# A graph network on one core: the preparation rewritten, with part of its work moved into the filter and the table stage

## The chip, the core and the metric

The kernel runs on one core of one Trainium2 chip. Its time is the device time of one execution in microseconds. Before the change the median of three runs is 7135.0 us (7131.79 to 7145.11). TensorE does matrix products, VectorE (DVE) and ScalarE (ACT) elementwise work, GpSimd (POOL) elementwise work and the indirect transfers, SyncE (SP) issues most plain transfers.

## What is computed

A graph of 12500 nodes with 128 features and 212500 edges, sorted by destination, goes through two residual blocks:

```python
edge_index = jnp.stack([src, dst])
h = jnp.maximum(_layernorm(x, axis=-1), 0.0)
# filter: receiver is src, sender is dst
f = shifted_softplus(edge_attr @ W1 + b1) @ W2 + b2
x = x + segment_sum(h[dst] * f, src)
h = jnp.maximum(_layernorm(x, axis=-1), 0.0)
# two relational convolutions, 8 relations, 4 basis matrices
W = jnp.einsum('rb,bio->rio', comp, basis)
seg = dst * 8 + edge_type
agg = segment_sum(h[src], seg);  cnt = segment_sum(1, seg)
conv = einsum('nri,rio->no', agg / max(cnt, 1), W) + h @ root + bias
x = x + conv2(relu(conv1(h)))
```

## The kernel before

Edges are taken in groups of 512 (`GE`), 416 groups (`NG`), nodes in blocks of 128, 98 blocks (99 with a spare, `NBX`). The program is five blocks of code with a barrier between them, and each engine runs through its own list in order: `prepare`, `filter_layer`, `make_table`, and `convolve` twice.

`prepare` (lines 323 to 887) loads the ids as 104 rows of 2048 (`ids`), casts and splits them, turns them into columns (`dstcol`, `srccol`, `etcol`) over TensorE, stores them row-wise in `rows_dram`, finds the first node of each group (`group_spans`, `group_bases`, `group_blocks`, `group_masks`), and takes the moments of all 99 blocks of x (`moments`, `variance`, `scales`). It normalizes 11 chunks (`NEARLY`) of three blocks (`CB`) and writes each as three bf16 parts to `split_dram` (`split_chunks`, L660 and L667). It counts how many edges of the first 252 groups (`NA`) have their source in each block: `count_slabs` (L741) makes one-hots of 16 high and 8 low digits for eight slabs of 128 columns, and TensorE multiplies them (L594). GpSimd forms the relation weights of both layers, `wrel[0]` and `wrel[1]`, in pieces of 128 columns (L503, L505). At the end VectorE makes the fix units, the ranks within a partition (`same_partition`) and the bias parts (`biases`).

`filter_layer` runs groups 0 to 251 in `plain`: load the edges (L997), turn them (L1114), first layer (L1120), log1p in three ScalarE steps (L1234, L1239, L1244), `soften` (L1360), second layer (L1129), gather of the sender rows by one-hot products, `message` (L1364), and four indirect scatters to `msg_dram` on GpSimd (L1536). The places come from ranks (L1391, L1394, L1404, L1407). In steps 0 to 175 the other 22 chunks of x are normalized, one in eight steps (`CHUNK_STEPS`). Four buffers (`total`, `NTO`) lie between VectorE and GpSimd. Groups 252 to 415 run in `adding`, where GpSimd adds them to `acc_dram` (L1551).

`make_table` goes over the 98 blocks: SyncE and GpSimd load two partial sums each (L1717 is GpSimd's), VectorE reduces them (L1684, tile `added`), normalizes, TensorE makes eight products with `wrel[0]`, SyncE stores 512 KB per block. The convolutions gather rows of this table with GpSimd's indirect DMAs (L1907).

Where a helper named `chain` issues an instruction, the engine then waits for that instruction's own semaphore.

## Time and profile before

| | before |
|---|---|
| median of three runs | 7135.0 us |
| the profiled execution, time | 7149.41 us |
| its span, first to last instruction | 7147.6 us |
| mean granted TensorE clock | 0.728 |
| GpSimd busy | 5383.4 us (75%) |
| TensorE, VectorE, ScalarE busy | 4359.0, 3819.8, 2911.5 us |

The span has five parts: `prepare` to about 154 us, `plain` to about 1450, `adding` to about 2710, `make_table` to about 2940, the rest the two convolutions. A busy share over the whole span says little about a part, so each part is read by its own windows.

### The profile page before, as it was taken

Reading aid. Unit: us, or ns where it says so; the run is one execution under the profiler, and the core shown is the slowest. Engines: PE = TensorE matmul, PEld = TensorE weight load, DVE = VectorE, ACT = ScalarE, POOL = GpSimd, SP = SyncE. Lnnn points to the kernel's source line nnn. Section 1 sums busy time; section 2 is a strip of 40 time slices with the busy share of each in tenths; the row PEclk is TensorE's granted clock in tenths of the full one; section 3 lists DMA queues with packets and bytes.
Section 4 is the critical chain, followed back from the end, with each engine's and each line's share of the span. In section 5 each row is a group of like instructions: output and inputs, shape, how many; then the busy total and the mean of one; then the engine's idle time right before and its main releaser. Section 6 shows DMA issues by size and latency. Waiting matters only on the chain. (4 is left out here: it accounts for less than half of the span.)

```text
span 7147.6 us, 113836 instructions
## 1 busy us (share of the span) xinstructions
PE 4359.0 (61%) x28573; PEld 3531.3 (49%) x28573; DVE 3819.8 (53%) x11981; ACT 2911.5 (41%) x7788; POOL 5383.4 (75%) x5304
## 2 busy tenths in 40 slices
PE   2888888888888887645555555555444444444444
PEld 1666666667777773444444444444333333333333
DVE  8888888868777877645555555555211111111111
ACT  2666666654444446523333333333222222222222
POOL 6777777778888885577777777777677777777777
PEclk6999999999999998756666666666555555555555
DMA  3766666589998988634444443333222222222222
GB/s 107 188 183 182 181 181 162 149 173 190 188 189 186 192 166 273 209 89 104 106 106 106 105 105 105 106 105 103 67 55 56 56 56 56 56 56 56 56 56 54
DMA packets 688258, 879.21 MB, mean 123 GB/s; under 512 B 132110, under 2 KB 512426, under 8 KB 687277
## 3 DMA queue, kind: packets, MB, share of 16 engines
q1 hardware_dynamic: 446088, 530.23, 26.9%
q0 software_dynamic: 238864, 340.26, 21.9%
q8 instruction: 246, 4.03, 0.2%
q14 instruction: 426, 3.49, 0.2%
q10 hardware_dynamic: 2634, 1.21, 0.1%
HBM read 615.41 MB, written 255.76 MB: 122 GB/s over the span
## 5 line engine op out<-in xcount | busy, mean ns | idle before, releaser
L1907 POOL DMA_INDIRECT got<-table_dram,cidx x3322 | 3154.0, 949 | 1057.3 <-issue 996.9
L1956 PE MATMUL bank<-got,share 128*128 128x128 f32 x6656 | 1632.7, 422 | 1856.0 <-DMA got<-table_dram,cidx 1855.5
L1956 PEld LDWEIGHTS bank<-got,share 128*128 128x128 f32 x6656 | 1400.6, 311 | 2010.3 <-DMA got<-table_dram,cidx 2009.7
L1536 POOL DMA_INDIRECT msg_dram<-total,idx x1008 | 986.7, 979 | 335.3 <-issue 281.1
L2010 ACT ACTIVATE share<-cto_node,etcol 128x128 f32<-128x128 bf16 x3328 | 1071.1, 393 | 354.0 <-DVE cto_node L2101 318.4
L1551 POOL DMA_INDIRECT acc_dram<-total,idx x653 | 1035.7, 1586 | 206.5 <-issue 194.6
L2000 ACT ACTIVATE cidx<-srccol 128x4 int32<-128x4 f32 x832 | 169.5, 205 | 2395.2 <-PE bank L1956 2381.6
L303 DVE SCALAR_TENSOR_TENSOR xs<-bank,mask_hi,xs 128x128 f32 x416 | 146.2, 351 | 1690.0 <-PE bank L1956 1690.0
L1129 PEld LDWEIGHTS bank<-w,soft 128*128 128x128 f32 x3328 | 446.1, 195 | 56.7 <-issue 41.5
L1129 PE MATMUL bank<-w,soft 128*128 128x128 f32 x3328 | 447.1, 278 | 0.0
L1120 PE MATMUL bank<-edges_t,w 128*128 128x512 f32 x832 | 428.9, 597 | 2.4 <-DVE soft L1360 2.4
L1211 PE MATMUL bank<-unit,unit_hot 128*128 128x128 f32 x2464 | 311.8, 279 | 137.9 <-DVE xs L1427 137.9
L303 DVE SCALAR_TENSOR_TENSOR hacc<-bank,mask_hi,hacc 128x128 f32 x416 | 146.0, 351 | 417.4 <-PE bank L1956 379.3
L1211 PEld LDWEIGHTS bank<-unit,unit_hot 128*128 128x128 f32 x2464 | 287.0, 191 | 146.6 <-issue 146.5
L1145 PE MATMUL bank<-win,to_edge 128*128 128x128 bf16 x4992 | 354.3, 222 | 6.1 <-DVE total L1364 4.6
L2101 DVE TENSOR_TENSOR cto_node<-iota_c,local 128x512 bf16<-128x512 bf16 x832 | 349.8, 421 | 6.9 <-PEq L1757 5.0
L1360 DVE SCALAR_TENSOR_TENSOR soft<-bank,neg_b,log1p 128x512 f32<-128x512 f32 x416 | 310.5, 746 | 66.7 <-ACT log1p L1244 62.8
L1308 ACT ACTIVATE total<-bank 128x258 f32<-128x258 f32 x328 | 108.6, 383 | 556.3 <-DMA acc_dram<-total,idx 520.2
L1145 PEld LDWEIGHTS bank<-win,to_edge 128*128 128x128 bf16 x4992 | 329.4, 114 | 10.9 <-DVE total L1364 7.2
L1939 PE MATMUL bank<-cwin,cto_edge 128*128 128x24 bf16 x1664 | 124.7, 189 | 313.5 <-DVE cwin L2060 313.2
L1234 ACT ACTIVATE log1p<-bank,b1c 128x512 f32<-128x512 f32 x416 | 287.2, 690 | 60.4 <-PE bank L1120 59.5
L1228 ACT ACTIVATE edges_t<-bank 128x512 f32<-128x512 f32 x416 | 248.4, 597 | 146.1 <-PE bank L1114 144.2
(262 smaller groups left out, 7877.8 us busy)
## 6 DMA issues: line engine op xcount, KB each, us to landing
edges<-in_edge_attr SPq DMA_DIRECT2D x415, 256.0 KB
unit<-msg_dram SPq DMA_DIRECT2D x616, 129.0 KB
clow<-rows_dram SPq DMA_DIRECT2D x416, 128.0 KB
got<-table_dram,cidx POOLq DMA_INDIRECT x3322
table_dram<-made SPq DMA_DIRECT2D x98, 512.0 KB, 5.0
table_dram<-umade SPq DMA_DIRECT2D x98, 512.0 KB, 3.0
low<-rows_dram SPq DMA_DIRECT2D x164, 256.0 KB
win<-split_dram SPq DMA_DIRECT2D x416, 96.0 KB
```

What stands on the lines that cost most here:

```text
L303: nc.vector.scalar_tensor_tensor(to, window, mask[:, bass.ds(entry, 1)], to, ALU.mult, ALU.add).then_inc(s_sum, 1)
L1120: nc.tensor.matmul(bank_z[s.slot(2, 1) if two_banks else 0][:, :], g.w1[:, :], edges_t[s.slot(2, 1)][:, :], start=True, stop=True).then_in ...
L1129: ins = nc.tensor.matmul(bank_e[:, j * F:(j + 1) * F], soft[k][:, j * P:(j + 1) * P], g.w2[:, :], start=False, stop=True, skip_group_check ...
L1145: ins = nc.tensor.matmul(bank[:, j * F:(j + 1) * F], to_edge[k][:, :, j], win[s.slot(NE, 2)][:, part * F:(part + 1) * F], start=windows.ow ...
L1211: ins = nc.tensor.matmul(reduced[m], unit_hot[b.slot(2, lag)][:, m, k, :], unit[b.slot(NU, lag)][:, m, k, 0:F], start=k == 0, stop=k == UN ...
L1360: v.scalar_tensor_tensor(soft[k][:, :], bank_z[k if two_banks else 0][:, :], g.neg_b1[:, 0:1], log1p[k][:, :], ALU.max, ALU.add).then_inc( ...
L1536: pool.indirect_dma_start(g.msg_dram[:, :], bass.IndirectOffsetOnAxis(ap=idx[k][:, j:j + 1], axis=0), total[k][:, j, :], None).then_inc(s_ ...
L1551: pool.indirect_dma_start(g.acc_dram[j][:, :], bass.IndirectOffsetOnAxis(ap=idx[k][:, j:j + 1], axis=0), total[k][:, j, 0:F], None, comput ...
L1907: pool.indirect_dma_start(got[k][:, j, :], None, g.table_dram[which][:, :], bass.IndirectOffsetOnAxis(ap=idx[k][:, j:j + 1], axis=0)).then ...
L1956: ins = nc.tensor.matmul(window[k], share[k][:, j, :], got[ka][:, j, :], start=j == 0, stop=j == TG - 1)
L2010: ins = nc.scalar.activation(share[k][:, j, :], to_node[k][:, :, j], ACT.Copy, scale=g.etcol[:, bass.ds(s.at(share_lag) * TG + j, 1)])
L2101: v.tensor_tensor(to_node[s.slot(2, 2)][:, :, :], g.iota_c[:, :, :], g.local16[:, bass.ds(s.at(2) * TG, TG)].unsqueeze(1).to_broadcast([P, ...
```

## The change

The preparation is written anew. Three chunks (`NEARLY = 3`) are normalized in it instead of 11, and moments are taken of 12 blocks instead of 99; the other 30 chunks are normalized in steps 0 to 239 of the filter, and their moments are taken there (`late_moments`, `late_deviation`, `late_shift`). Most of x is loaded after the ids have been handled. Square root and reciprocal become a logarithm and an exponential. The histogram uses 13 high and 8 low digits in two slabs of 504 columns, each digit one comparison with a constant (`low_hots`, `high_hots`). Casts of 2048 columns go to ScalarE. The relation weights come in seven instructions of 1024 columns (`relation_term`), for the first layer in `prepare`, for the second in steps 2 to 8 of `make_table`. The bias parts go to GpSimd. The ranks within a partition, the residues and the fix units move to VectorE's list in `plain`. The first two edge tiles are loaded and turned in `prepare`, and the first goes through log1p there.

```diff
@@ prepare
-    slabs = [(c, min(SLAB, NTA - c)) for c in range(0, NTA, SLAB)]
+    HIGH = -(-NBX // LOW)
+    SLAB = NTA // 2
...
@@ GpSimd in prepare
-                for r in range(R):
-                    w = g.wrel[k][:, r * F:(r + 1) * F]
-                    for b in range(NBASIS):
-                        c = r * NBASIS + b
-                        chain(nc.gpsimd.tensor_scalar(scaled[:, :] if b else w, basis_sb[k][:, b, :], comp_sb[k][:, c:c + 1], None, ALU.mult))
-                        if b:
-                            chain(nc.gpsimd.tensor_tensor(w, w, scaled[:, :], ALU.add))
+            for step in range(2 * NBASIS - 1):
+                relation_term(nc, chain, g.wrel[0][:, :], scaled[:, :], basis_sb, comp_sb[:, :], step)
+def relation_term(nc, chain, wrel, scaled, basis_sb, comp_sb, step):
+    b = (step + 1) // 2
+    if step and step % 2 == 0:
+        chain(nc.gpsimd.tensor_tensor(wrel, wrel, scaled, ALU.add))
+    else:
+        chain(nc.gpsimd.tensor_tensor((scaled if step else wrel).rearrange("p (r f) -> p r f", f=F),
+                                      basis_sb[:, b, :].unsqueeze(1).to_broadcast([F, R, F]),
+                                      comp_sb.rearrange("p (r b) -> p r b", b=NBASIS)[:, :, b:b + 1].to_broadcast([F, R, F]), ALU.mult))
...
@@ ScalarE in prepare
+            act.wait_ge(s_made, MADE_SHIFTS)
+            first_part(0)
+            first_part(1)
+            act.wait_ge(s_ids[2], 16 * PIECES)
+            nc.scalar.activation(type_f, type_i, ACT.Copy).then_inc(s_cast, 1)
+            act.wait_ge(s_made, MADE_HIGH_BITS)
+            nc.scalar.activation(parts[:, 0, :], src_i, ACT.Copy).then_inc(s_cast, 1)
...
+            act.wait_ge(so.s_tr, 1)
+            nc.scalar.activation(so.edges_t[0][:, :], bank_t[:, :], ACT.Copy).then_inc(so.s_trc, 1)
...
+            nc.scalar.activation(so.log1p[:, :], so.log1p[:, :], ACT.Ln, bias=1.0).then_inc(so.s_ln, 1)
...
@@ VectorE in prepare
+            def low_hots(n):
+                for d in range(LOW):
+                    v.tensor_scalar(one_lo[:, :, d, :], digit_i[:, n * SLAB:(n + 1) * SLAB].rearrange("p (b c) -> p b c", c=LOW), float(d), None, ALU.is_equal)
+            def high_hots(n):
+                for d in range(HIGH):
+                    ins = v.tensor_scalar(one_hi[:, d, :], block_i[:, n * SLAB:(n + 1) * SLAB], float(d), None, ALU.is_equal)
+                ins.then_inc(s_binned, 1)
...
@@ VectorE in the filter
+            def late_moments(m):
+                at = (m + g.NEARLY) * CB
+                if m == 1:
+                    dve.wait_ge(so.s_rest, 16 * (REST + 1))
+                for b in range(CB):
+                    ins = v.bn_stats(late_bn[:, b, :], g.xs[:, at + b, :])
+                ins.then_inc(s_late, 1)
+                dve.wait_ge(s_late, m * 3 - 2)
+                for b in range(CB):
+                    ins = v.bn_aggr(late_norm[:, b, :], late_bn[:, b, :])
+                ins.then_inc(s_late, 1)
...
                 def chunk_step(s):
                     step(s)
+                    if s.c == 1:
+                        same_partition(chain)
...
+                    if s.slot(CHUNK_STEPS, 0) == 4 and s.use(CHUNK_STEPS, 0) + 1 < g.NLATE:
+                        late_moments(s.use(CHUNK_STEPS, 0) + 1)
+                    if s.slot(CHUNK_STEPS, 0) == 6 and s.use(CHUNK_STEPS, 0) + 1 < g.NLATE:
+                        late_shift(s.use(CHUNK_STEPS, 0) + 1)
@@ make_table, GpSimd
             def step(s):
+                if s.c == 2:
+                    pool.wait_ge(s_basis, 32)
+                if 2 <= s.c < 2 * NBASIS + 1:
+                    relation_term(nc, chain, g.wrel[1][:, :], scaled[:, :], basis_sb, comp_sb[:, :], s.c - 2)
```

GpSimd's list at the start of its arithmetic in `prepare`, before (`ids` pieces and iotas lie ahead; `p_weights` is the landing of the weights):

```order
L493 IOTA unit_row 128x504
L503 TENSOR_SCALAR wrel<-basis_sb,comp_sb 128x128 [waits p_weights]
L503 TENSOR_SCALAR scaled<-basis_sb,comp_sb 128x128 [waits p_wrel]
L505 TENSOR_TENSOR wrel<-wrel,scaled 128x128 [waits p_wrel]
L503 TENSOR_SCALAR scaled<-basis_sb,comp_sb 128x128 [waits p_wrel]
```

and after:

```order
L510 IOTA unit_row 128x504
L514 MEMSET neglog 128x128 [waits p_weights]
L515 TENSOR_SCALAR neglog<-neglog,b1c 128x128 [waits p_pool]
L516 TENSOR_SCALAR neg_b<-b1c 128x1
L339 TENSOR_TENSOR wrel<-basis_sb,comp_sb 128x1024 [waits p_pool]
L339 TENSOR_TENSOR scaled<-basis_sb,comp_sb 128x1024 [waits p_pool]
L337 TENSOR_TENSOR wrel<-wrel,scaled 128x1024 [waits p_pool]
```

The 112 instructions of 128 columns became seven of 1024, followed by the bias parts.

GpSimd's list at the start of `make_table`, before (`sums` are the partial sums that it loads, `t_added` is VectorE's reduction):

```order
L1717 DMA sums_0<-acc_dram 128x128 x8
L1717 DMA sums_0<-acc_dram 128x128 [waits t_added_0]
L1717 DMA sums_0<-acc_dram 128x128
L1717 DMA sums_0<-acc_dram 128x128 [waits t_added_0]
L1717 DMA sums_0<-acc_dram 128x128
```

and after:

```order
L1776 DMA sums_0<-acc_dram 128x128 x4
L339 TENSOR_TENSOR wrel<-basis_sb,comp_sb 128x1024 [waits t_basis_0]
L1776 DMA sums_0<-acc_dram 128x128 [waits t_wrel_0]
L1776 DMA sums_0<-acc_dram 128x128
L339 TENSOR_TENSOR scaled<-basis_sb,comp_sb 128x1024
L1776 DMA sums_0<-acc_dram 128x128 [waits t_wrel_0]
L1776 DMA sums_0<-acc_dram 128x128
L337 TENSOR_TENSOR wrel<-wrel,scaled 128x1024
L1776 DMA sums_0<-acc_dram 128x128 [waits t_added_0,t_wrel_0]
```

The loads of blocks 2 to 8 now each have a wide instruction ahead of them, the first of which waits for the basis.

VectorE's list from the filter's barrier to its third step, after (`same` holds the one-hots and ranks, `unit` is scratch here):

```order
L1421 TENSOR_TENSOR same<-iota_c,src_blk 128x396
L1333 SCALAR_TENSOR_TENSOR soft<-bank,neg_b,log1p 128x512 [waits f_ln]
L1365 COPY unit<-src_blk 128x126x4
L1366 TENSOR_SCALAR unit<-src_blk 128x126x4 [waits f_chain]
L1367 MEMSET within 128x2 [waits f_chain]
L1368 TENSOR_TENSOR within<-unit 128x1007 [waits f_chain]
L1370 TENSOR_TENSOR unit<-unit 128x1006 [waits f_chain]
L1371 TENSOR_TENSOR within<-within,unit 128x1006 [waits f_chain]
L1370 TENSOR_TENSOR unit<-unit 128x1005 [waits f_chain]
L1371 TENSOR_TENSOR within<-within,unit 128x1005 [waits f_chain]
L1398 TENSOR_TENSOR unit<-unit 128x384 [waits f_chunk_act,f_chain]
L1314 TENSOR_SCALAR to_edge<-low,want 128x512 [waits f_rows0]
```

Before, `same_partition` stood in `prepare`; here it stands between the first `soft` and the first one-hots.

## Rows read from the trace of the kernel before

**Rows 1.** The page's costliest groups: count, busy us, mean ns, idle us before them.
```profile
L1907 POOL DMA_INDIRECT got<-table_dram,cidx x3322 | 3154.0, 949 | 1057.3 <-issue 996.9
...
L1536 POOL DMA_INDIRECT msg_dram<-total,idx x1008 | 986.7, 979 | 335.3 <-issue 281.1
...
L1551 POOL DMA_INDIRECT acc_dram<-total,idx x653 | 1035.7, 1586 | 206.5 <-issue 194.6
```

**Rows 2.** Windows, the preparation: busy us of PE, PEld, DVE, ACT, POOL; PEclk, DMA, GB/s.
```profile
0.00:154.60 154.60, 22.77 (x197) 20.10 (x197) 135.76 (x307) 35.77 (x72) 101.59 (x125) 0.60 0.37 97
```

**Rows 3.** GpSimd's waits over the span: us in total, times, longest.
```profile
POOL msg_dram L1536 <- issue: 281.1, 922, 0.3
...
POOL sums L1717 <- DVE added L1684: 105.0, 91, 2.9
...
POOL msg_dram L1536 <- DVE total L1364: 38.4, 34, 28.3
```

**Rows 4.** Timeline, VectorE's first work on the ids: start, us, idle before.
```profile
15.39 1.23 DVE L638 TENSOR_SCALAR spare<-ids 104x2048 int32<-104x2048 int32 x1 [6.97 <-DMA ids<-in_dst]
```

**Rows 5.** Groups by shape in the first 155 us: busy us, mean ns, idle.
```profile
L646 DVE BATCH_NORM_STATS2 bn<-xs 128x6 f32<-128x128 f32 x99 | 19.4, 276 | 0.0
L741 DVE TENSOR_TENSOR ids<-iota_c,ids 128x2048 bf16<-128x2048 bf16 x7 | 16.6, 2370 | 0.1
...
L544 ACT ACTIVATE split<-rest 128x384 bf16<-128x384 f32 x11 | 5.6, 510 | 0.7 <-DVE rest L667 0.7
L627 DVE CAST ids<-ids 104x2048 f32<-104x2048 int32 x3 | 3.7, 1223 | 0.1
...
L632 DVE TENSOR_REDUCE span<-ids 104x4 f32<-104x2048 f32 x1 | 2.3, 2277 | 0.0
...
L759 DVE TENSOR_SCALAR spare<-unit_row,end 128x504 bf16<-128x504 int32 x1 | 0.5, 482 | 0.0
```

**Rows 6.** GpSimd by shape in the first 155 us, and two timeline rows.
```profile
L503 POOL TENSOR_SCALAR scaled<-basis_sb,comp_sb 128x128 f32<-128x128 f32 x48 | 55.1, 1147 | 4.6
L505 POOL TENSOR_TENSOR wrel<-wrel,scaled 128x128 f32<-128x128 f32 x48 | 27.6, 575 | 4.0
...
L493 POOL IOTA unit_row<- 128x504 int32 x1 | 0.5, 538 | 0.0
...
L490 POOL IOTA bin_i<- 128x128 int32 x1 | 0.2, 225 | 0.0
...
99.33 8.78 POOL L503 TENSOR_SCALAR scaled<-basis_sb,comp_sb 128x128 f32<-128x128 f32 x1
...
111.38 0.45 POOL L505 TENSOR_TENSOR wrel<-wrel,scaled 128x128 f32<-128x128 f32 x1
```

**Rows 7.** Timeline, from the preparation's last VectorE instruction to the first scatter.
```profile
154.01 0.19 DVE L841 COPY bias<-bpart 1x128 bf16<-1x128 bf16 x1
...
166.02 0.75 DVE L1360 SCALAR_TENSOR_TENSOR soft<-bank,neg_b,log1p 128x512 f32<-128x512 f32 x1 [9.85 <-ACT log1p L1244]
...
171.37 1.18 POOL L1536 DMA_INDIRECT msg_dram<-total,idx  x1 [28.32 <-DVE total L1364]
```

**Rows 8.** Timeline of VectorE in the plain part, and a wait of 300:1300.
```profile
1009.24 0.34 DVE L1341 TENSOR_SCALAR to_edge<-low,want 128x512 bf16<-128x512 bf16 x1
...
1013.47 0.34 DVE L1341 TENSOR_SCALAR to_edge<-low,want 128x512 bf16<-128x512 bf16 x1
...
1018.74 0.56 DVE L1371 TENSOR_TENSOR unit<-unit 128x384 f32<-128x384 f32 x1
...
DVE idx L1407 <- ACT total L1278: 87.5, 83, 3.3
```

**Rows 9.** The table stage: two timeline rows and one window (columns as rows 2).
```profile
2712.94 6.35 POOL L1717 DMA_DIRECT2D sums<-acc_dram  x10 [5.67 <-POOLq L907]
...
2732.44 1.04 DVE L1684 TENSOR_REDUCE added<-sums 128x128 f32<-128x512 f32 x1
...
2750.00:2900.00 150.00, 141.38 (x465) 73.49 (x464) 131.78 (x467) 124.40 (x333) 70.52 (x133) 1.00 1.00 351
```

More of the change, by code:

```diff
@@ new lines, in _, with count_slab @@
+            joint, totals, ends = g.bank[5][0:LOW * LOW, 0:BINS], g.bank[5][0:BINS, P:P + 1], g.bank[5][:, P + 1:P + 2]
+            def count_slab(n):
+                pe.wait_ge(s_binned, n + 1)
+                for c in range(0, SLAB, LOW):
+                    ins = nc.tensor.matmul(joint, one_lo[:, c // LOW, :, :].rearrange("p d c -> p (d c)"), one_hi[:, :, c:c + LOW],
+                                           start=n == 0 and c == 0, stop=n == 1 and c == SLAB - LOW)
+                ins.then_inc(s_counted, 1)
@@ L636, in dst_parts @@
-            def dst_parts():
-                dve.wait_ge(s_ids[0], 16 * PIECES)
-                chain(v.tensor_scalar(idt, ids[0], 7, None, ALU.arith_shift_right))
-                chain(v.tensor_copy(parts[:, 0, :], idt))
-                chain(v.tensor_scalar(idt, ids[0], P - 1, None, ALU.bitwise_and))
-                v.tensor_copy(parts[:, 1, :], idt).then_inc(s_parts, 1)
-            def moments(k):
-                dve.wait_ge(s_x[k], 32 if k == 2 else 16)
-                for b in range(bounds[k], bounds[k + 1]):
-                    v.bn_stats(bn[:, b, :], g.xs[:, b, :]).then_inc(s_bn, 1)
@@ new lines, in _ @@
+            dve.wait_ge(s_iota, 9)
+            chain(v.tensor_copy(first, first_i))
+            chain(v.tensor_copy(done, done_i[:, :]))
+            chain(v.tensor_copy(ready, ready_i))
+            dve.wait_ge(s_ids[1], 16 * PIECES)
+            v.tensor_copy(work, src_i).then_inc(s_float, 1)
+            dve.wait_ge(s_ids[0], 16 * PIECES)
+            by_group = dst_i.rearrange("q (s e) -> q s e", s=4)
+            chain(v.tensor_reduce(span[:, 0, :], by_group, AX_X, ALU.min))
+            chain(v.tensor_reduce(span[:, 1, :], by_group, AX_X, ALU.max))
@@ new lines, in _ @@
+            chain(v.scalar_tensor_tensor(last[WIDE:QP, :], dst_i[WIDE:QP, EQ - GE:], float(PAD_DST), dst_i[WIDE:QP, EQ - GE:], ALU.is_lt, ALU.mult))
+            v.tensor_reduce(span[WIDE:QP, 1, 3:4], last[WIDE:QP, :], AX_X, ALU.max).then_inc(s_span, 1)
+            dve.wait_ge(s_cast, CAST_SRC16)
+            v.tensor_scalar(src_i, dst_i, P - 1, None, ALU.bitwise_and).then_inc(s_made, 1)
+            dve.wait_ge(s_col_tr, SRC * 4 + 4)
+            v.tensor_copy(work, dst_i).then_inc(s_float, 1)
@@ new lines, in _ @@
+            chain(v.tensor_copy(g.ctl[:, :], fits[:, :]))
+            chain(v.tensor_scalar(off_f[:, :], off_f[:, :], g.part[:, 0:1], 1.0 / P, ALU.add, ALU.mult))
+            chain(v.scalar_tensor_tensor(off_f[:, :], off_f[:, :], 1.0, off_f[:, :], ALU.is_ge, ALU.subtract))
+            chain(v.tensor_scalar(g.want[:, :], off_f[:, :], -float(P), None, ALU.mult))
+            dve.wait_ge(s_counted, COUNTED_SLAB1)
+            some = slice(0, LOW * LOW)
+            by_high = by_bin[some, 0:BINS].rearrange("p (d c) -> p d c", c=LOW)
@@ L1516, in other_program @@
             def other_program():
+                chain = Chain(dve, s_chain)
+                residues(chain)
+                chain(v.tensor_scalar(g.neg_nid[:, :], g.base_f[:, :], g.part[:, 0:1], -1.0, ALU.add, ALU.mult))
+                for m in range(1, g.NLATE):
+                    late_moments(m)
+                    late_shift(m)
                 chunk_remainder(0)
```

848 lines of the change are left out of this document (422 added, 426 removed).

## The prediction

> **What bounds the kernel now.** I read the costliest groups first [rows 1], then the windows [rows 2], then GpSimd's own waits [rows 3]. GpSimd issues three kinds of indirect DMA, 1008 + 653 + 3322 of them, each 0.95 to 1.59 us long, and before nearly each it stands 0.30 us on "issue". In the filter's first part that makes a step of four scatters, 4 x (0.979 + 0.28) = 5.0 us. Its waits for anything but issue are small there: 38.4 us in all for the message, of which 28.3 us is the very first one [rows 3]. So from its first scatter at 171.37 us to the end the kernel runs at GpSimd's pace, with two exceptions: the table stage between filter and convolutions, where GpSimd waits 105.0 us for VectorE [rows 3] and the DMA share is 1.00 at 351 GB/s [rows 9], and all that lies ahead of the first scatter.
>
> That head is the preparation: 154.2 us, VectorE busy for 135.8 of 154.6 us, TensorE in 22.8, ScalarE in 35.8 [rows 2]. VectorE bounds it. GpSimd is busy for 101.6 us beside it, but its last relation term ends before VectorE does, so it isn't the bound. After the last VectorE instruction of the preparation (starts at 154.01, takes 0.19) the first scatter comes 17.2 us later [rows 7].
>
> **The new preparation, step by step, on VectorE.** The old order has 307 VectorE instructions there. One-input work on integers or floats takes 1.22 us for 2048 columns and 0.48 for 504 [rows 5], so 0.48 ns a column (the fast pace) and 0.24 us fixed. A reduction of 2048 takes 2.28, the slow pace of about 1 ns a column. This prices most of the new list.
> 1. Until the source ids have landed. Before, VectorE starts on the destination ids at 15.39 us after 6.97 us of idle time [rows 4]. The queue then holds the whole of x, 6.4 MB. Now only 12 of 98 blocks of x are queued ahead, but ids are still 2.5 MB. I take 14.5 us; the constants (some 35 small ones, 0.15 to 0.5 us) fit in ahead of it.
> 2. Two reductions of 2048 columns at 2.28, three casts or masks of 2048 at 1.22, three passes over 1008 at 0.72 by the fast pace, small ones 1.1: 4.6 + 3.7 + 2.2 + 1.1 = 11.6, to 26.
> 3. 12 moments instead of 99 (0.276 each, overlapping: 99 are 19.4 busy, so 2.4), five variance steps 1.2, a mask 1.2, shifts 0.9: to 32.
> 4. Here VectorE waits for ScalarE, which now has four casts of 2048 columns. A ScalarE cast of 384 columns takes 0.51 [rows 5]; 2048 lie between VectorE's 1.2 and 5.3 x 0.51 = 2.7, and I take 1.9. ScalarE gets the scales at 31.7, then makes two first parts (three relus and such a cast each, some 1.8 us), then two wide casts: 31.7 + 3.6 + 3.8 = 39.
> 5. The digit comparisons: 21 instructions of 504 columns per slab, two slabs. The nearest row is 0.48 us for the same shape with a pointer operand; with a constant and back to back I take 0.40, so 8.4 a slab. Before, the seven full slabs of high digits alone were 16.6 us [rows 5], against 17 now for both digits of all slabs. With the five splitting steps of 0.6 between: to 50, group bases 4.2, the second slab 8.2: 62. Group blocks and masks 5.7: 68.
> 6. The tail goes over TensorE: 63 matmuls of the second slab, two turned edge tiles, the first layer (about 1.9, at the half clock; rows 2 have 0.60 as this stretch's mean), and then three exchanges with VectorE for the histogram: 10 us, to 78.
>
> Each of these seams is a semaphore, and GpSimd works beside it. The 64 + 48 small instructions for both layers' relation weights become 7 wide ones of 1024 columns, for the first layer only. The trace shows no such width. A 128-column add costs GpSimd 0.575 on average, 0.45 where nothing disturbs it [rows 6]: eight times 0.45 is 3.6 us, an upper end; the slope between its iotas of 128 and 504 columns (0.225 and 0.538, so 0.83 ns a column) gives 0.45 + 0.75 = 1.2, a lower end. I take the middle, 2.4 us. Seven are 17 us and hidden behind VectorE.
>
> But not free: while VectorE ran comparisons without a gap, one scaled term took GpSimd 8.78 us, where their mean is 1.15 [rows 6]. If each keeps the other out, a GpSimd instruction of 2.4 us can hold VectorE up as well, in the worst case seven times, 17 us. I take half of it, 8 us: the preparation ends at 86. It saves 154 - 86 = **68 us**. Its ends: 76 (nobody held up) and 108 (rival B).
>
> The Trainium skill (SBUF — State Buffer, section "SBUF: two separate sides") says that VectorE in a two-port mode and GpSimd take their shared ports as an exclusive lock for the whole instruction, and the loser blocks. The row of 8.78 us agrees for GpSimd as the loser. By that rule longer GpSimd instructions make each hold-up of VectorE longer: with all seven held, the sum would be 9 us worse, at 51; with none, 8 better. The skill's GPSIMD Engine Reference (section 3.1) has 4497 ns for an add of 2048 columns, which halved would be an estimate of 2.25 us for one of 1024; no row here shows it.
>
> **The start of the filter.** The two first edge tiles are loaded, turned and taken through log1p (the first) ahead of the barrier. In the trace VectorE sits idle for 9.85 us until that log1p, at 166.02 [rows 7]. This wait goes; what is late next is VectorE itself, since the same-partition chain (eight instructions on 504 or 1007 columns, at the slow pace up to 1.2 us each, some 6.5 us) now stands between its first soft and the first one-hots. I count 2.4 us to the end of that soft, 6.5 chain, 0.6 remainder, 3.5 for hot, ranks and place, 0.8 message: 13.8 us in place of 17.2. That saves **3 us**; ends 0 and 7.
>
> **The 30 late chunks in place of 22, and the moments in the steps.** VectorE's step is 1013.47 - 1009.24 = 4.23 us where nothing holds it [rows 8], so 33.9 for eight steps. A chunk adds two subtractions of 0.56 [rows 8]: 35.0. The late moments add three statistics (up to 0.28 each), three aggregations, a shift and a semaphore round, 1.8 us: 36.8, against GpSimd's 8 x 5.07 = 40.6. VectorE's wait for the scatter-paced total, 87.5 us in 1000 us [rows 8], is that slack. So the eight more chunk periods, residues and fix units cost **nothing** as long as GpSimd covers them; the x blocks that are loaded later have 25 us of a nearly idle DMA behind them.
>
> **The table stage pays.** The second layer's 7 wide instructions now stand in GpSimd's order in front of the loads of blocks 2 to 8, the first of them behind a wait for the basis. Before, those loads were issued 0.53 us apart up to the fourth block, and VectorE reduced block 8 at 2732.44, 19.5 us after GpSimd's first load at 2712.94 [rows 9]. Now: basis at 4 us, then 2.4 + 1.06 for each block: block 8's loads are out at 4 + 7 x 3.5 = 28.5, landed and reduced at 31. The rest of the stage is bound by DMA (share 1.00 [rows 9]) and gives nothing back. Loss 31 - 19.5 = 11.5, say **11 us**; with 1.2 us each it is 3, with 3.6 each 20.
>
> **Sum.** 68 + 3 - 11 = 60 us. The profiled execution took 7149.4 us (span 7147.6 and 1.8 around it), so it would be 7089; the median of the runs shown, 7135.0, lies 14.4 below that execution, and carries the same difference: 7135 - 60 = **7075 us**, 0.84% faster.
>
> **Rivals.**
> *A, more is hidden than I think.* The wide instructions cost 1.2 us and hold nobody up: preparation ends at 76, table stage loses 3: 78 + 3 - 3 = 78, so 7057. For it: VectorE waits at step 4 anyway. Against: the 8.78 us row.
> *B, the comparisons lose the two-column pace and the lock bites fully.* The low digits are written in pieces of 8 columns with gaps. 504 columns at the slow pace are 0.48 + 0.24 = 0.72: 42 x 0.32 = 13 us more, and 9 more of hold-up: the preparation ends at 108. With the table stage at 20: 46 + 3 - 20 = 29, so 7106. For it: no row has this pattern. Against: the one-input rows go at the fast pace.
> *C, slower.* Late moments make a ring: VectorE's moments, ScalarE's two roots, VectorE's shift, within three steps. If both engines wait in it, VectorE becomes the bound of 240 steps. It decides when the new work in eight steps passes 40.6 - 35.0 = 5.6 us. Slower by 0.2% needs 60 + 14 = 74 us over 30 periods, so 2.5 us beyond that, 8.1 in all where I count 1.8. At 9 us: 30 x 3.4 = 102, so 7135 - 60 + 102 = 7177. Against: ScalarE and VectorE both run ahead of GpSimd by four buffers.
> *D, the same ring at about 7.6 us gives the gain back:* 30 x 2.0 = 60, so 7135.
>
> **Chances.** What a measurement here can tell from no change is about 0.2%, 14 us. Forecast 0.60, A 0.15, B 0.16, C 0.05, D 0.04. The range leaves out most of C and D and the outer ends of A and B: 7050 to 7105. Faster 0.91, within 0.2% 0.04, slower 0.05.
>
> **What would show it.** The first scatter should come near 100 us instead of 171.37, VectorE's last instruction of the preparation near 86. The relation rows of GpSimd should have a mean of about 2.4 us; in the preparation VectorE rows that fall on them should be stretched. The scatter's step should still be 5.07 us over all 252 steps, with "issue" as what ends the idle time, and VectorE's wait for the total smaller but there. The table stage should be about 11 us longer from GpSimd's first load to its first gather, with block 8 reduced near 31 us. From the first gather on nothing should differ. The forecast is wrong if the preparation ends beyond 100 us, or GpSimd's idle time in the filter gets a releaser other than issue.

## The result, and where the time went

The changed kernel takes 7107.87 us (7102.22 to 7110.84, five runs) against 7135.0 (7131.79 to 7145.11, five runs now): the ratio is 0.996, 95% interval 0.9949 to 0.9972. A later comparison gave 7102.54 against 7135.27, ratio 0.9954 (0.9941 to 0.9968). It is faster, but by 27 to 33 us where 60 were forecast, and 7107.87 lies outside the range of 7050 to 7105.

The page of the changed kernel, its groups that answer to [rows 1] (count, busy us, mean ns, idle us before them):

```profile
L1968 POOL DMA_INDIRECT got<-table_dram,cidx x3322 | 3170.6, 954 | 1056.4 <-issue 998.3
...
L1584 POOL DMA_INDIRECT msg_dram<-total,idx x1008 | 989.7, 982 | 329.6 <-issue 273.8
...
L1599 POOL DMA_INDIRECT acc_dram<-total,idx x653 | 1042.1, 1596 | 207.1 <-issue 197.4
```

The gathers take 954 ns each where they took 949, and the scatter-adds 1596 for 1586. Neither was touched by the change. The preparation as one window (it now ends at 83.9 us), answering to [rows 2]:

```profile
0.00:83.90 83.90, 23.61 (x209) 20.73 (x209) 67.31 (x145) 37.46 (x48) 32.36 (x32) 0.95 0.60 153
```

VectorE has 145 instructions there instead of 307, and 67.3 us of work instead of 135.8. GpSimd's waits are much what they were [rows 3]. Of these lines the first and the last are the filter's: the scatter's issue, and its wait for VectorE, of which the very first one is 22.6. The two between are the table stage's and the convolutions':

```profile
POOL msg_dram L1584 <- issue: 273.8, 898, 0.3
...
POOL sums L1776 <- DVE added L1737: 96.3, 83, 3.3
POOL got L1968 <- ACT cidx L2061: 58.1, 47, 22.6
POOL msg_dram L1584 <- DVE total L1337: 35.1, 42, 22.6
```

Since the first profile of the kernel before was a long one (7149.4 with a median of 7135.0), I profiled both kernels again, on one chip. Their stages, each read off GpSimd's timeline from its first to its last DMA of a kind (us):

| stage | before, again | after, again | gain | forecast |
|---|---|---|---|---|
| to the first scatter | 172.06 | 100.10 | 72.0 | 71 |
| scatters, 252 groups | 1289.3 | 1290.7 | -1.4 | 0 |
| seam, then scatter-adds | 7.5 + 1233.4 | 8.5 + 1240.0 | -7.6 | 0 |
| first partial sum to first gather | 234.0 | 240.8 | -6.8 | -11 |
| first gather to the end | 4189.8 | 4214.8 | **-25.0** | 0 |
| whole span | 7131.7 | 7100.5 | 31.2 | 60 |

So the preparation did what was forecast, and the loss is where nothing was expected: in the two convolutions, whose gathers the change does not touch. The same groups of the two repeats, the kernel before and then the changed one:

```profile
L1907 POOL DMA_INDIRECT got<-table_dram,cidx x3322 | 3146.0, 947 | 1055.4 <-issue 1002.0 <-ACT cidx L2000 53.4
```

```profile
L1968 POOL DMA_INDIRECT got<-table_dram,cidx x3322 | 3171.5, 955 | 1056.0 <-issue 1001.1 <-ACT cidx L2061 54.9
```

All 25.5 us are busy time of GpSimd, 8 ns on every gather; the idle time is the same within 0.6 us. The times from one gather's start to the next are 1.24 to 1.26 us nearly always; their mean without the few long ones (those within 0.025 us of the tenth percentile, some 3200 of 3321) is what the experiments call the gather floor: 1.2485 before and 1.2559 after. In the first pair it was 1.2511 and 1.2561.

The new list at work in the preparation, changed kernel, timeline (start, us):

```profile
15.11 1.23 DVE L726 CAST ids<-ids 104x2048 f32<-104x2048 int32 x1 [3.25 <-DMA ids<-in_src]
...
20.88 2.25 DVE L732 SCALAR_TENSOR_TENSOR split<-ids 8x512 f32<-8x512 int32 x1
...
24.98 3.21 POOL L337 TENSOR_TENSOR wrel<-wrel,scaled 128x1024 f32<-128x1024 f32 x1
25.90 3.37 DVE L738 CAST ids<-ids 104x2048 f32<-104x2048 int32 x1
...
28.27 3.37 POOL L339 TENSOR_TENSOR scaled<-basis_sb,comp_sb 128x1024 f32<-128x1024 f32 x1
...
29.20 0.67 DVE L741 CAST block_i<-srccol 128x1008 int32<-128x1008 f32 x1
...
81.60 0.48 DVE L829 TENSOR_SCALAR wrel<-unit_row,end 128x504 bf16<-128x504 int32 x1
...
98.91 1.21 POOL L1584 DMA_INDIRECT msg_dram<-total,idx  x1 [22.57 <-DVE total L1337]
```

VectorE's cast of 2048 columns takes 1.23 us with GpSimd idle and 3.37 beside a wide term. The wide terms are stretched too: this sum takes 3.21 us and this product 3.37, where they take 2.36 and 1.91 undisturbed. VectorE's last instruction of the preparation starts at 81.60, the filter's first at 83.94, the first scatter comes at 98.91.

### The profile page after: what moved, and what is told of

Same layout as the page of the kernel before. It is cut to its first block and busy times, and to the rows that moved or that the text cites. A ratio compares the mean times of both kernels' runs of the same rounds, so it can differ in the third digit from the quotient of the medians.

```text
span 7108.6 us, 113941 instructions
## 1 busy us (share of the span) xinstructions
PE 4364.8 (61%) x28575; PEld 3529.9 (50%) x28575; DVE 3803.4 (54%) x12059; ACT 2941.2 (41%) x7857; POOL 5353.9 (75%) x5218
## 5 line engine op out<-in xcount | busy, mean ns | idle before, releaser
L1599 POOL DMA_INDIRECT acc_dram<-total,idx x653 | 1042.1, 1596 | 207.1 <-issue 197.4
```

Of the source, the lines that this page charges most:

```text
L1599: pool.indirect_dma_start(g.acc_dram[j][:, :], bass.IndirectOffsetOnAxis(ap=idx[k][:, j:j + 1], axis=0), total[k][:, j, 0:F], None, comput ...
```

## The experiments

The stages of all kernels, read from their profiles (one execution of each; the floor of the scatter-adds is worked out as that of the gathers). "Convolutions" is the time from the first gather to the end, and falls into four levels: 4190 and 4200 without, 4215 and 4226 with slow gathers. The second of each pair, about 10 us higher, goes with the execution and not with the kernel, since the kernel before shows both: the floor of the filter's scatters is then 1.2656 and not 1.2630 us too. In terms_tail it lies between, at 1.2648, with 1.2581 for the gathers.

| kernel | median us | first scatter | scatter-adds: floor | sums to gather | gather floor | convolutions |
|---|---|---|---|---|---|---|
| before | 7135.0 | 171.4 | 1.8579 | 235.1 | 1.2511 | 4199.6 |
| before_again | 7133.3 | 172.1 | 1.8572 | 234.0 | 1.2485 | 4189.8 |
| after | 7107.9 | 98.9 | 1.8627 | 243.1 | 1.2561 | 4215.1 |
| after_again | 7102.5 | 100.1 | 1.8624 | 240.8 | 1.2559 | 4214.8 |
| table_prep | 7072.8 | 108.3 | 1.8567 | 234.1 | 1.2484 | 4190.4 |
| no_custom | 7102.7 | 100.8 | 1.8625 | 240.2 | 1.2561 | 4216.3 |
| touch | 7117.6 | 99.3 | 1.8631 | 240.9 | 1.2590 | 4225.9 |
| pad8 | 7114.2 | 100.1 | 1.8621 | 241.7 | 1.2559 | 4214.8 |
| before_terms_late | 7176.6 | 165.5 | 1.8581 | 241.1 | 1.2590 | 4225.8 |
| no_terms | 7104.0 | 91.0 | 1.8573 | 241.9 | 1.2589 | 4225.9 |
| before_one_memset | 7142.6 | 171.0 | 1.8572 | 232.9 | 1.2484 | 4190.0 |
| loads_late | 7072.1 | 106.6 | 1.8560 | 234.4 | 1.2484 | 4189.7 |
| pad1 | 7096.5 | 98.5 | 1.8623 | 240.3 | 1.2559 | 4214.2 |
| terms_tail | 7110.0 | 100.2 | 1.8630 | 242.4 | 1.2581 | 4223.2 |
| before_one_mult | 7158.0 | 172.6 | 1.8572 | 234.0 | 1.2559 | 4214.7 |
| before_one_add | 7166.3 | 170.5 | 1.8573 | 237.6 | 1.2560 | 4216.8 |
| terms_twice | 7109.1 | 100.1 | 1.8621 | 248.7 | 1.2559 | 4215.2 |
| no_late_terms | 7068.7 | 100.5 | 1.8564 | 234.9 | 1.2485 | 4190.2 |
| before_small_add | 7161.2 | 171.5 | 1.8604 | 232.5 | 1.2559 | 4214.7 |
| before_add_last | 7137.3 | 172.2 | 1.8621 | 234.6 | 1.2484 | 4190.8 |

The kernels were compared in groups, each with its own runs of the kernel before, whose medians were 7135.3, 7146.8, 7141.3, 7130.8 and 7133.0; so the ratios in the text count, not differences between rows. The medians of no_terms, loads_late, pad1, before_one_mult, before_one_add, terms_twice and no_late_terms, and the 7130.8, are single runs, for which there is no interval.

### Is it the kernel or the run, and which part of the change?

**before_again** and **after_again**: no edit.

> The kernel before, once more, as a control for two questions. The floor of the start-to-start time of GpSimd's gathers was 1.2511 us in the profile of before and 1.2561 us in that of after, 3322 of them, so 16.6 us. Theory K (the floor belongs to the kernel, by where its code lies or by what instructions it holds): 1.251 again, within 0.001. Theory E (it belongs to the execution, the program's loading or the chip): it moves by several thousandths. The ratio to the kernel before should be 1.000, and how far it is off tells what a ratio of these comparisons can mean.

> The changed kernel once more. Theory K (the gather floor belongs to the kernel): 1.256 us again, and 7108 us. Theory E (it belongs to the execution): another floor, and with a floor of 1.251 the profiled execution would be some 16 us shorter, 7094. The stretches that the change does touch should repeat under both: first scatter 98.9, from first partial-sum load to first gather 243.1 us.

Ratio 0.9999 (0.999 to 1.0008) and 0.9954 (0.9941 to 0.9968). The floor of after repeated within 0.0002; that of before moved by 0.0026, since its first run was of the higher level. Between the two kernels 0.0074 stay, 3321 times: 25 us. It belongs to the kernel. It also lasts: the first half of the gathers of after_again has a floor of 1.2560, the second 1.2559.

**table_prep**: the second layer's terms go back to the preparation.

```diff
@@ prepare, GpSimd, behind the first layer's terms
+            pool.wait_ge(s_weights2, 32)
+            for step in range(2 * NBASIS - 1):
+                relation_term(nc, chain, g.wrel[1][:, :], scaled[:, :], basis_sb2, comp_sb2[:, :], step)
@@ make_table, GpSimd
-                if s.c == 2:
-                    pool.wait_ge(s_basis, 32)
-                if 2 <= s.c < 2 * NBASIS + 1:
-                    relation_term(nc, chain, g.wrel[1][:, :], scaled[:, :], basis_sb, comp_sb[:, :], s.c - 2)
```

> The changed kernel with the seven wide relation terms of the second layer back in the preparation, behind those of the first on GpSimd; its weights are loaded on ScalarE's queue there. GpSimd stood idle for 27.5 us in the new preparation, and seven terms take about 16 us. Theory T (the terms in front of the loads lengthen the table stage, and hide in the preparation): from the first partial-sum load to the first gather 235 us instead of 243.1, the first scatter within 3 us of 98.9, so 7100, ratio to the changed kernel 0.9989. Rival U (they only move: wide terms hold VectorE up in the preparation, and it pays): first scatter at 105 to 107 us, table stage 235, total 7108. Rival V (the table stage is bound by DMA anyway and its 8 us are due to something else, such as slower transfers after a changed acc layout): stage stays at 243, total 7108 or more.

Ratio to before 0.9913 (0.99 to 0.9927), median 7072.8, 30 us under the changed kernel in the same comparison; no theory had that. By stages of the profiles: preparation 8.2 us longer (rival U is right on that), table stage 6.7 shorter (so T is right on this and V falls), scatter-adds 6.4 shorter, and the convolutions 24.4 shorter. Its gathers:

```profile
L1971 POOL DMA_INDIRECT got<-table_dram,cidx x3322 | 3147.6, 947 | 1055.8 <-issue 999.6 <-ACT cidx L2064 56.2
```

947 ns again. Of the versions that leave nothing out it is, with loads_late, the fastest, and it beats both kernels.

**no_custom**: the other way to write three instructions of VectorE.

```diff
-            chain(v.tensor_tensor_reduce(out=blk_f[:, :], in0=done, in1=blk_f[:, :], scale=1.0, scalar=-float(NG),
-                                         op0=ALU.subtract, op1=ALU.max, accum_out=widest[:, 2:3]))
+            chain(v.tensor_tensor(blk_f[:, :], done, blk_f[:, :], ALU.subtract))
+            chain(v.reduce_max(widest[:, 2:3], blk_f[:, :], AX_X))
```

> The changed kernel with its three combined subtract-and-maximum instructions on VectorE (which the kernel before did not have in this form) each written as a subtraction and a reduction; three short instructions more, all in the preparation, some 1.5 us. Theory X (a program that holds such an instruction runs GpSimd's indirect transfers 5 ns slower each): the gather floor goes back to 1.251 us, total 7108 + 1.5 - 20 = 7090. Rival (it has nothing to do with it): floor as in the changed kernel's own repeat, total 7108 to 7110.

Theory X falls: 1.2561 us, ratio 0.9956 (0.9943 to 0.997).

**before_terms_late**: that one part alone, in the kernel before (in `prepare` the loop over layers runs over the first only, and `make_table` gets what the changed kernel has).

```diff
-            for k in range(2):
+            for k in range(1):
                 for r in range(R):
@@ make_table, GpSimd
+                if 2 <= s.c < 2 * NBASIS + 1:
+                    relation_term(nc, chain, g.wrel[1][:, :], scaled[:, :], basis_sb, comp_sb[:, :], s.c - 2)
```

> The kernel before with this one part of the change: the second layer's relation terms are taken out of the preparation, and made by seven wide instructions ahead of the loads of blocks 2 to 8 in the table stage, their weights loaded there. Preparation: GpSimd wasn't its bound, so the first scatter stays within 3 us of 171. Both theories: table stage 241 to 243 us instead of 234. Theory O: with first use after the filter, gather floor 1.256 and scatter-add floor 1.862 us, so in all 7135 + 7 + 25 + 4 = 7171, slower by 0.5%. Theory L: any floor, most likely that of before, 1.248, and 7142.

Ratio 1.0043 (1.0026 to 1.006): 30 us slower, with the preparation 6.5 us *shorter* than in the repeat of before (more than the 3 allowed; half as many small terms beside VectorE) and the table stage 7.0 longer. Its convolutions take 4225.8 us, 26.2 more than the 4199.6 of before, both with the higher level. So the convolutions' loss comes with this part, in both kernels.

### What in that part?

**touch** (two 32-byte reads early) and **pad8** (GpSimd's code moved by eight):

```diff
@@ touch, ScalarE in prepare
+            act.dma_start(touch[0:1, 0:8], comp[1][0:2, :].rearrange("(a r) b -> a (r b)", a=1)).then_inc(s_weights, 16)
+            act.dma_start(touch[0:1, 8:16], basis[1][0, 0:1, 0:8]).then_inc(s_weights, 16)
@@ pad8, GpSimd in prepare
+            for k in range(8):
+                chain(nc.gpsimd.memset(pad[:, :], 0.0))
```

> The changed kernel, with two reads of 32 bytes each from the second layer's comp and basis on ScalarE's queue in the preparation; all else stands, the seven late terms in the table stage too. The one thing it changes besides is that these two DRAM tensors are first used before the filter and not after it, so that acc_dram and the tables take the same places in the program's table of tensors as in the kernel before. Theory O (the order in which DRAM tensors are first used sets the cost of each scatter-add and gather): gather floor 1.248, scatter-add floor 1.857 us, so 3322 x 0.0077 + 653 x 0.0056 = 29 us less, 7073. Rival (it is something in where GpSimd's instructions lie): 1.256 and 1.862 us, 7103.

> The changed kernel with eight memsets of 16 columns more on GpSimd in the preparation, where it is idle: from there on each of its instructions stands eight places later, and its first scatter stands 58th as in the version with the terms in the preparation. The order of first use stays. Theory O: floors as in the changed kernel, 1.256 and 1.862 us, 7103 us. Theory L (the place of GpSimd's code sets the cost): 1.248 and 1.857 us, 7073.

Both theories fall: ratios 0.9956 (0.9939 to 0.9973) and 0.9958 (0.9944 to 0.9972), floors slow in both.

**before_one_memset**, **loads_late** and **pad1**:

```diff
@@ before_one_memset, GpSimd in make_table
+                if s.c == 2:
+                    nc.gpsimd.memset(pad[:, :], 0.0)
@@ loads_late: table_prep, SyncE in make_table
+            sp.dma_start(comp_sb[:, :], comp.rearrange("r b -> (r b)").partition_broadcast(P)).then_inc(s_basis, 16)
+            sp.dma_start(basis_sb[:, :, :], basis.rearrange("b i o -> i b o")).then_inc(s_basis, 16)
@@ pad1, GpSimd in prepare
+            chain(nc.gpsimd.memset(pad[:, :], 0.0))
```

> The kernel before with one GpSimd instruction more, a memset of 16 columns on one partition between the loads of blocks 1 and 2 in the table stage. Moving the second layer's terms there, alone, cost the kernel before 30 us, nearly all of it in the convolutions, where each gather took 1.2590 us in place of 1.2485 to 1.2511. Theory G (any arithmetic instruction of GpSimd in the table stage, among its DMAs, leaves it with slower gathers): floor 1.256 to 1.259 us, total + 25, ratio 1.0035. Theory W (it takes the terms themselves, by their form or their count): floor 1.2485 or 1.2511, ratio 1.000. Theory S (it is SyncE's two loads of comp and basis in the table stage): the same as W.

> The version with all 14 terms in the preparation, 7073 us, with SyncE's two loads of the second layer's comp and basis put back at the head of the table stage, where nothing uses what they bring. Theory S (the loads set the floor): gather floor 1.256 or 1.259 us, 7098. Theories G and W: 1.2484 or 1.2510 us, 7073.

> The changed kernel with one memset of 16 columns more on GpSimd in the preparation, so that all that follows on it stands one place later, an odd number where the eight of the earlier run were even. In the changed kernel every second scatter-add took about 0.01 us longer, and none of the kernels without or with twice the seven wide terms shows that. Theory P (a matter of odd and even places): the scatter-add floor falls to 1.857 us, or rises, and the gather floor may move too. Otherwise 1.8625 and 1.256 or 1.259 us.

Theory G falls (ratio 1.0002, 0.9992 to 1.0011), theory S falls (a single run, floor 1.2484), and so does P: every second scatter-add stayed longer after a shift by one. By how much was put too high in the expectation: 0.004 us and not 0.01 (means of the floor by place in after_again, 1.8638 for the first and third of four, 1.8601 and 1.8604 for the others; 1.8636, 1.8641, 1.8599 and 1.8600 in pad1). What is left is the terms themselves.

**before_one_mult**, **before_one_add**, **terms_twice**, **no_late_terms**:

```diff
@@ before_one_mult, GpSimd in make_table, s.c == 2
+                    nc.gpsimd.tensor_tensor(spare[:, :].rearrange("p (r f) -> p r f", f=F),
+                                            g.wrel[1][:, 0:F].unsqueeze(1).to_broadcast([F, R, F]),
+                                            g.wrel[1][:, F:F + R].rearrange("p (r b) -> p r b", b=1).to_broadcast([F, R, F]), ALU.mult)
@@ before_one_add, the same place
+                    nc.gpsimd.tensor_tensor(spare[:, :], g.wrel[1][:, :], g.wrel[1][:, :], ALU.add)
@@ terms_twice, GpSimd in make_table, after the last load
+            for k in range(2 * NBASIS - 1):
+                relation_term(nc, chain, g.wrel[1][:, :], scaled[:, :], basis_sb, comp_sb[:, :], k)
@@ no_late_terms
-                    relation_term(nc, chain, g.wrel[1][:, :], scaled[:, :], basis_sb, comp_sb[:, :], s.c - 2)
+                    chain(nc.gpsimd.memset(g.wrel[1][:, :], 0.0))
```

> The kernel before with one wide product on GpSimd in the table stage, of the form of the relation terms (both inputs spread by a stride of zero, 1024 columns, into a spare tile), between the loads of blocks 1 and 2. Theory F (this form of instruction sets the state): gather floor 1.256 or 1.259 us, 7160. Theory N (it takes several): 1.2485 or 1.2511, 7135.

> The same with one plain sum of 1024 columns in place of the product. If the second input from SBUF is what matters and not the stride of zero, 1.256 or 1.259 us and 7160. Theory F: 1.2485 or 1.2511 and 7135.

> The changed kernel with the seven terms of the second layer made once more behind GpSimd's last load of partial sums (the same values again). Theory E (a matter of count: 14 in a row in the preparation left all fast, 7 did not): gather floor 1.2485 or 1.2511 us, scatter-add floor still 1.8625 with every second one longer. Theory F, or any without a count: 1.256 or 1.259.

> The changed kernel without the second layer's terms (their tile is filled with zeros by one instruction in the table stage, so the second convolution lacks its relations). Theory F: the seven terms of the preparation have left the scatter-adds slow, and they leave the gathers slow as well, 1.256 or 1.259 us. If only terms between GpSimd's DMAs of the same stage count: 1.2485 or 1.2511. The table stage: 235 us if the terms ahead of the loads cost the 7 us.

One wide instruction is enough, of either form: 1.2559 and 1.2560, 7158.0 and 7166.3 in single runs beside one of 7130.8. So not the stride of zero, and not a count (terms_twice stays slow). Without the late terms the gathers are fast although the preparation's seven terms ran, so theory F as I had put it (the form sets a state, wherever it runs) falls too. The memset in that kernel is not what makes them fast, since table_prep has none and is as fast.

**before_small_add** and **before_add_last**: the smallest such instruction, ahead of the gathers and behind them.

```diff
@@ before_small_add: the memset of before_one_memset replaced
-                    nc.gpsimd.memset(pad[:, :], 0.0)
+                    nc.gpsimd.tensor_tensor(pad[:, :], g.wrel[1][0:1, 0:16], g.wrel[1][0:1, 0:16], ALU.add)
@@ before_add_last, GpSimd in convolve, after its last gather
+            if which == 1:
+                nc.gpsimd.tensor_tensor(pad[:, :], g.wrel[1][0:1, 0:16], g.wrel[1][0:1, 0:16], ALU.add)
```

> The kernel before with one GpSimd sum of two inputs, 16 columns on one partition, in the very place and size of the memset of before_one_memset (ratio 1.0002). One such sum of 1024 columns made the gathers slow. Theory F2 (any instruction with two inputs there is enough, whatever its size): gather floor 1.256 or 1.259 us, 7141 + 25 = 7166, ratio 1.0035. Rival (it is the size, or the length of some 2 us): 1.2485 or 1.2511, ratio 1.000.

> The kernel before with the same small sum behind GpSimd's last gather of the second convolution, so after all that it could slow. Theory R (a state that running it leaves): nothing changes, gather floor 1.2485 or 1.2511, ratio 1.000. Theory B (that it stands in the program at all, in a stage after the preparation, is enough): 1.256 or 1.259 us, ratio 1.0035.

Ratio 1.0042 (1.0025 to 1.0059) and 1.0005 (0.9995 to 1.0015). The memset and the sum in the table stage, each from its own kernel's timeline, and then each kernel's group of gathers:

```profile
2710.89 0.10 POOL L1716 MEMSET pad<- 1x16 f32 x1
```

```profile
2709.44 0.23 POOL L1716 TENSOR_TENSOR pad<-wrel 1x16 f32<-1x16 f32 x1
```

```profile
L1910 POOL DMA_INDIRECT got<-table_dram,cidx x3322 | 3146.7, 947 | 1055.3 <-issue 1002.0 <-ACT cidx L2003 53.3
```

```profile
L1910 POOL DMA_INDIRECT got<-table_dram,cidx x3322 | 3170.0, 954 | 1056.3 <-issue 1003.8 <-ACT cidx L2003 52.5
```

Two programs that differ in this one instruction; the one with two inputs takes 0.13 us longer itself and 23.3 us longer in the 3322 gathers. Behind the last gather it does nothing to them:

```profile
7124.90 0.94 POOL L1908 DMA_INDIRECT got<-table_dram,cidx  x1 [0.30 <-issue]
7125.87 0.20 POOL L1913 TENSOR_TENSOR pad_c<-wrel 1x16 f32<-1x16 f32 x1
```

So the trigger is shown: one sum or product on GpSimd in the table stage, ahead of the gathers, at either size tried (1x16 or 128x1024). What property of it counts is narrowed down less: all that was tried there has two inputs, and the memset has none. A copy or another instruction with one input was not tried, so "it reads SBUF at all" is a rival to "it has two inputs". How it acts is open. That it leaves a state behind, which lasts over both convolutions, fits the gathers if what runs in the preparation doesn't count: there 48 sums (before), seven terms (no_late_terms) and fourteen (table_prep) leave them fast. Why the table stage differs was not tried.

The scatter-adds follow no rule that I can name. They run before the table stage, yet were slow in before_add_last (1.8621), where all that was added stands after them, and fast in no_late_terms (1.8564), where all that was taken away stood after them. But such instructions also stand behind them in before_terms_late, no_terms, before_one_mult and before_one_add, and there they are fast (1.8572 to 1.8581), and in before_small_add they are between (1.8604).

### The other terms: hold-ups and the table stage

**no_terms**: without the preparation's seven terms.

```diff
-            for step in range(2 * NBASIS - 1):
-                relation_term(nc, chain, g.wrel[0][:, :], scaled[:, :], basis_sb, comp_sb[:, :], step)
+            chain(nc.gpsimd.memset(g.wrel[0][:, :], 0.0))
```

> The changed kernel with the seven relation terms of the first layer in the preparation left out (their tile is filled with zeros by one instruction, so the first convolution lacks its relations). It shows what these wide GpSimd instructions cost VectorE. The prediction put 8 us of hold-up on them. If they hold VectorE up: the first scatter comes 5 to 8 us earlier, at 92 to 94, and VectorE's casts of 2048 columns take 1.23 us each. If they don't, since VectorE waits elsewhere in that stretch anyway: 98 to 99 us.

A single run. The first scatter comes at 91.0, 8 to 9 us earlier. The same instructions of VectorE as above, now alone:

```profile
21.81 0.69 DVE L731 SCALAR_TENSOR_TENSOR split<-ids 8x512 f32<-8x512 int32 x1
22.54 0.68 DVE L732 TENSOR_REDUCE span<-split 8x1 f32<-8x512 f32 x1
23.25 1.23 DVE L735 TENSOR_SCALAR ids<-ids 104x2048 int32<-104x2048 int32 x1
24.39 1.22 DVE L737 CAST ids<-ids 104x2048 f32<-104x2048 int32 x1
```

0.69 for 2.25, 1.22 for 3.37. With seven more terms there (table_prep and loads_late) the first scatter comes 6.5 to 8.2 us later than in after_again.

**terms_tail**: the late terms behind the last load.

```diff
-                if 2 <= s.c < 2 * NBASIS + 1:
-                    relation_term(nc, chain, g.wrel[1][:, :], scaled[:, :], basis_sb, comp_sb[:, :], s.c - 2)
             blocks(pool, step)
+            for k in range(2 * NBASIS - 1):
+                relation_term(nc, chain, g.wrel[1][:, :], scaled[:, :], basis_sb, comp_sb[:, :], k)
```

> The changed kernel with the second layer's seven terms behind GpSimd's last load of partial sums in the table stage, not ahead of blocks 2 to 8. From that last load to the first gather were 21.9 us in the changed kernel, and seven terms take about 15, so they should hide. Table stage (first load to first gather): 235 to 236 us instead of 241 to 243 if the terms ahead of the loads cost it, 241 or more if the barrier now waits for them. The gathers: theories G and W expect 1.256 or 1.259 us as in the changed kernel, or, if only what stands between GpSimd's DMAs matters, 1.2485. So 7096 with slow gathers, 7071 with fast ones.

Ratio 0.9953 (0.9937 to 0.997), and the stage is 242.4, so nothing is won. Its timeline on GpSimd:

```profile
2861.61 1.06 POOL L1772 DMA_DIRECT2D sums<-acc_dram  x2 [1.15 <-DVE added L1737]
2862.74 1.91 POOL L339 TENSOR_TENSOR wrel<-basis_sb,comp_sb 128x1024 f32<-128x1024 f32 x1
...
2875.55 2.34 POOL L337 TENSOR_TENSOR wrel<-wrel,scaled 128x1024 f32<-128x1024 f32 x1
2892.26 1.04 POOL L1967 DMA_INDIRECT got<-table_dram,cidx  x1 [14.38 <-ACT cidx L2060]
```

The last load comes 212.8 us after the first one instead of 218.5: the terms ahead of the loads did cost 5.7. But 14.4 of the 22 us that I took for cover lie behind the last term and the barrier, which the terms now hold up: the first gather is 29.6 us behind the last load instead of 22.3.

In the changed kernel itself, block 8 (the ninth reduction) and the terms in front of its load:

```profile
2674.77 2.37 POOL L337 TENSOR_TENSOR wrel<-wrel,scaled 128x1024 f32<-128x1024 f32 x1
2677.43 2.66 POOL L1776 DMA_DIRECT2D sums<-acc_dram  x5 [0.29 <-POOL wrel L337]
```

```profile
2680.22 1.05 DVE L1737 TENSOR_REDUCE added<-sums 128x128 f32<-128x512 f32 x1 [0.34 <-DMA sums<-acc_dram]
```

## Why the prediction was wrong, point by point

**What bounds the kernel** was read rightly: GpSimd's issue from the first scatter on, VectorE before it. The same reading says what a floor that moves is worth: 3322 gathers times 7.5 ns.

**The preparation** came as forecast: 83.9 us for 86 (its last VectorE instruction ends at 82.1), first scatter 98.91 for 99.8, a gain of 72.5 for 71 in the first pair. Of its parts, the hold-up by wide GpSimd terms was put at 8 us and is 8 to 9. The wide terms cost 1.91 (product) to 2.36 us (sum) undisturbed, where 2.4 were taken for all, and 2.6 to 2.75 on average beside VectorE. ScalarE's casts of 2048 columns take 1.91 and 1.89 for the 1.9 taken. Six of VectorE's instructions beside the terms are stretched, by 0.9 to 2.2 us each and 9.9 us together (the cast and the mask over 2048 columns, L738 and L736, two integer steps over 1008 columns, and two short instructions with two inputs). The rest of what VectorE does there is not: the reductions (0.68 us over 512 columns, as without the terms), the 12 statistics (0.273 us each for 0.276), and the cast of 1008 columns at 29.20 (0.67), beside a wide term that itself takes 3.37. So the worst case of 17 us did not come, though VectorE was not idle from 20.9 us to the end of the terms at 39.2. The rule of the Trainium skill that was weighed (SBUF — State Buffer, section "SBUF: two separate sides", an exclusive lock for the whole instruction) agrees with the stretched casts and masks; the 9 us more that it would give with all seven held up did not come. In the table stage, too, the sums over 512 columns stay at 1.01 to 1.06 us beside the terms (1.04 alone), while the sums of 128 columns with two inputs (L1743) take 1.55 to 2.24 for 0.28. The first layer in the tail, put at about 1.9 us at the half clock, took 1.02; the granted clock of 70 to 84 us was 0.74.

**The start of the filter** took 15.0 us from its first instruction (83.9) to 98.91, where the kernel before took 16.7 (154.70 to 171.37), so 1.7 were saved for 3. From VectorE's last instruction of the preparation, from which the 13.8 and the 17.2 were counted, it is 16.8 (82.1 to 98.91): 1.8 us of it VectorE is idle, since ScalarE's last copies hold up the barrier. What the preparation saved more (72.1 for 68, counted to the same instruction) made up for that.

**Late chunks and moments at no cost**: 1.4 us over 252 steps, with the scatter's issue still what ends the idle time. Right; rivals C and D did not happen.

**The table stage** was put at 11 lost, and 6.8 to 8.0 were. Block 8 was reduced at 29.8 us behind the first load, forecast 31, where it had been 19.5: so 10.3 us came in, and the term that was off is "gives nothing back", by 2 to 4 us.

**"From the first gather on nothing should differ"** is the step that failed: a term put at nothing, without a row or a reason. It differs by 25.0 us. The scatter-adds, which the prediction also put at nothing, differ by 6.6; 3.4 of that are 653 times 5.2 ns, and the rest, a few longer ones, varies as much between kernels with the same floor (1235.5 in pad1, 1240.0 in after_again). The sum with what was measured: 60 - 25.0 - 6.6 - 0.9 - 1.4 + 1.0 (preparation) + 4.2 (table stage) = 31.3, and the two repeats' spans differ by 31.2. Nothing in the trace of before shows the effect. What the order of instructions did show is that the change put arithmetic of GpSimd into a stage in which it had only DMAs, and I priced it by its own length alone.

**"carries the same difference: 7135 - 60"**: the 14.4 us between the profiled execution and the median were taken as a constant. Most of it, 10 us in the convolutions alone, was the higher level of that one execution; the second profile of the same kernel had a span of 7131.7. That the forecast was taken from the median was right, and the first pair of profiles overstates the gain (39 us of span) for the same reason.

**Rivals.** B had 7106 and looks like a hit; its mechanism was not there. The preparation ended at 84, not 108, and comparisons of high digits ran at 0.42 us for 504 columns, near the 0.40 taken; the low digits took 0.67 on average, beside 0.48 for a plain row of that width, so the gaps may cost something; other steps made up for it.

## What to carry to other kernels

Where one engine issues thousands of like instructions, their floor is a term of every forecast: read it in both kernels, to the nanosecond, before stages are compared. In this kernel arithmetic of GpSimd is better kept out of the stage ahead of the gathers (table_prep); elsewhere, try the placement with a single small instruction first. Cover counts only up to the next barrier: of an idle stretch, ask which part lies on which side of it. And a profile that lies 0.2% over the median of its kernel should be repeated before any stage of it is believed to a few microseconds.

## What the runs showed of the hardware that was not expected

- One GpSimd sum of 1x16 elements (0.23 us) in the table stage makes each of 3322 later indirect gathers 7.5 ns longer, 25 us in all; a memset of the same size in the same place doesn't, nor does the same sum after the last gather. Whether an instruction with one input would was not tried.
- The floor of the scatter-adds rose with one sum that stands behind them in the program (before_add_last, 1.8621 against 1.8572 us), so there it isn't a state left by an instruction that ran; but the same kind of instruction behind them in other kernels left it at 1.8572 to 1.8581. Every second one is about 0.004 us longer in the changed kernel. Both are open.
- All of GpSimd's scatters and gathers have a second level 2.6 to 3.1 ns higher, in some executions, in both kernels: 1.2656 for 1.2630, and 1.2511 for 1.2485 or 1.2590 for 1.2559.
